# Last two batches dense, three sorted groups of two, and near latents copied from the gather table

## The chip, the cores and the metric

The kernel runs on one core of a Trainium2 chip. The metric is the device time of one execution in microseconds (us); lower is better. The kernel before takes 724.29 us (median of three runs, 724.17 to 724.37). Of the engines, TensorE (PE) multiplies, VectorE (DVE) and ScalarE (ACT) do elementwise work, GpSimd (POOL) does elementwise work and issues the indirect transfers, and SyncE (SP) issues all other transfers.

## What is computed

Eight batches of 256 tokens with 128 features pass three blocks, each followed by a residual sum and a layer norm:

```python
x = layernorm(x + attn(x))        # sparse attention: 96 keys per token, 64 local, 32 by index scores
x = layernorm(x + retention(x, ctx, ctx))   # 16 heads of 8, decay mask
x = layernorm(x + ffn(x))         # 8 experts of 128 -> 512 -> 128, top 2 of a softmax router
# attention values are latents: c_kv = x @ W_dkv (32 wide), gathered per token
# ffn: all_out[t, e] = relu(x W1[e] + b1[e]) W2[e] + b2[e];  y[t] = sum over top 2 of prob * all_out
```

(The reference has sequence length 128 and batch 2 as nominal constants, but takes both from its input: 8 x 256.) Everything is fp32.

## The kernel before

The five engines have programs of their own, written by one function `program` that walks through steps and slots and calls the same named pieces for every engine; each engine then does its share of a piece, in this order, and semaphores tie the engines together. A step is one batch: step n runs `stage_b` (attention of batch n, 16 query tiles), and beside it `stage_a` of batch n+1 (projections, index scores, key choice), `stage_c` of batch n-1 (output projection, layer norm, retention, layer norm) and `stage_d` of batch n-2 or n-1 (router). A step has 20 slots (`NS`). Step 8 has no attention left: it runs the end of `stage_c` of batch 7, its router, and the expert work that is still due. Steps 0 to 7 and step 8 are told by their first slot below.

**Experts, sorted.** Batches are put in groups. When all routers of a group are through, `tile_list` computes where each token goes (DVE), POOL scatters the tokens to DRAM with four indirect transfers per batch (`sorted_tokens`), and the group is worked in tiles of 128 rows of one expert each: `fetch` and `tile` load rows and the expert's weights (578 KB), PE turns the rows (`turn_rows`), multiplies by W1 (`first`) and W2 (`second`), SP stores the tile to DRAM (`expert_rows`). `collect` gathers each token's two rows back (four indirect transfers per batch, POOL), `summed` weighs and adds them (POOL), `means` and `normed` are the layer norm (DVE, ACT, POOL). A group has as many tiles as its worst case needs: `most_tiles`, 11 for one batch and 15 for two. Before, the groups are (0), (1,2), (3,4), (5,6): 56 tiles. `plan` puts a group's tile entries (k = -2 up to its number of tiles) on nine slots a step (`TILE_SLOTS`), from slot 6 of the step in which its list is made on; in step 8 they stand on `END_SLOTS`. So lists are made in steps 2, 4, 6 and 8, and the last group is worked wholly in step 8 (`g == ALONE`, with PSUM banks of its own).

**Experts, dense.** Batch 7 is not sorted: after step 8, `dense` runs all eight experts over its 256 tokens, weighs each result by the gate (zero for six experts of eight) and adds it on DVE. One such expert is called a unit here. Units 1 to 7 also carry the last group's `collect`, `summed`, `means` and `normed`.

**Near latents.** `weigh` multiplies attention weights with latents of keys near the query tile, `ckw`: 96 keys for each of six window positions, keys on partitions. Before, `stage_a` makes it with six matmuls (L991) beside the two that make the key table `ktab` (whose first 32 columns hold the same latents for all 256 tokens), and ACT copies it from PSUM (L1417).

**Order.** Each engine runs its queue in order. A wait for a semaphore holds all that stands behind it on its engine.

Of the kernel before, what the change touches and what calls it, by code (L numbers as in the profile page):

```python
# [47 lines left out]

def most_tiles(batches):
# [17 lines left out]
MEAN_LATE = 8  # L67
END_SLOTS = (0, 1, 2, 3, 7, 8, 9, 9.5, 10, 11, 11.5, 12, 13, 13.5, 14, 15, 15.5, 16, 17, 17.5, 18, 19)


def plan():
# [19 lines left out]
TILE_AT, GATHER_AT, SUM_AT, MEAN_AT, NORM_AT = plan()  # L91

# [122 lines left out]
def build(nc, io, out):  # L215
    ctx = ExitStack()
    with ctx:
# [110 lines left out]
        x2T = sb("x2T", [128, L])  # L328
# [6 lines left out]
        hs = qall[:, 1 - DENSE % 2, :].rearrange("p (u f c) -> p u f c", u=2, f=4)  # L335
        accd, gg = xr[:, 1 - DENSE % 2, :, :], sb("gg", [128, 2, NE])
# [19 lines left out]
        d_put = [sig(f"d_put{i}", 32, 1) for i in range(2)]  # L356
        d_lat = [sig(f"d_lat{i}", 96) for i in range(2)]
# [62 lines left out]
        own_ve, r_gate, e_ln = sig("own_ve", 0), sig("r_gate", 1), sig("e_ln", 1)  # L420
# [6 lines left out]
        def first_bank(g, t):  # L427
            return bH if g < ALONE else (bH, bG)[t % 2]

        def program(stage_a, stage_b, stage_c, stage_d, tile_list, fetch, tile, collect, summed, means, normed, dense, dense_end):  # L430

            listed = {GROUPS[g][0][-1] + 2: g for g in range(len(GROUPS))}
            for step in range(-2, NB + 1):
# [4 lines left out]
                for s in range(NS):  # L438
# [68 lines left out]
        def _(sp):  # L507
# [51 lines left out]

            def stage_b(s, i):  # L560
# [1493 lines left out]
```

## Time and profile before

| | us |
|---|---|
| median of three runs | 724.29 |
| profiled execution, whole | 720.47 |
| its span, first to last instruction | 718.7 |
| step 0 begins / step 8 begins | 40.5 / 599.7 |
| busy: PE, DVE, ACT, POOL | 590.9, 477.9, 365.8, 276.9 |

Steps are told apart by PE's first score matmul of a batch (L1042: 40.5, 100.1, 164.0, 234.0, 302.9, 378.5, 449.6, 527.0 us); batch 7 has no successor, so step 8 is put 2.5 us behind the output projection of batch 7 (597.2 us, L1128), which is where the next step begins in the steps before. PE's busy time is not PE at its peak, since matmuls overlap; the idle gaps and what ended them say more.

### The profile page before, as it was taken

What the parts mean: (1) busy time and instruction counts of PE and PEld (TensorE: products, weight loads), DVE (VectorE), ACT (ScalarE), POOL (GpSimd) and SP (SyncE); (2) the same over time, 40 slices, a digit from 0 to 9 for tenths busy, and PEclk for the clock granted to TensorE, in tenths of its full rate; (3) what the DMA queues carried; (4) which work ended last, traced back from release to release, by engine and by line L of the source; (5) the groups of instructions that cost most, each with busy time, mean ns of one, the idle gap of its engine ahead of it and who ended that gap; (6) DMA issues with size and microseconds to landing.
All of it is one profiled execution on the core that took longest, in us unless ns stands there. A gap on an engine that the chain in (4) does not pass through costs nothing.

```text
span 718.7 us, 22380 instructions
## 1 busy us (share of the span) xinstructions
PE 590.9 (82%) x8245; PEld 451.5 (63%) x8245; DVE 477.9 (67%) x1743; ACT 365.8 (51%) x1273; POOL 276.9 (39%) x441
## 2 busy tenths in 40 slices
PE   5479969987899899869897999789858996478794
PEld 4245745664568677636686778656646775278684
DVE  1948758967986797678867976788646773324334
ACT  4354645654555566454555665555435653235432
POOL 0406513802940184159601740389431001641062
PEclk9856787998799999976999999989988999679998
DMA  5110081030407341404163336042463331466751
GB/s 158 52 60 21 21 277 60 21 121 14 142 19 230 96 119 45 134 26 145 26 223 98 108 93 222 26 134 62 123 188 122 104 106 42 136 201 213 235 173 43
DMA packets 57251, 79.74 MB, mean 111 GB/s; under 512 B 9200, under 2 KB 45368, under 8 KB 55992
## 3 DMA queue, kind: packets, MB, share of 16 engines
q1 hardware_dynamic: 55352, 74.65, 34.0%
q0 software_dynamic: 1792, 3.67, 1.8%
q8 instruction: 66, 1.08, 0.6%
q14 instruction: 41, 0.34, 0.1%
HBM read 61.69 MB, written 10.32 MB: 100 GB/s over the span
## 4 chain that ended last, share of the span: by engine, by line
PE 37%; issue 12%; DVE 9%; POOL 8%; ACT 7%; another core or an unknown queue 1%; DMA 1%; SPq 0%; DVEq 0%; POOLq 0%; ACTq 0%
PE bH L1240 5%; PE bR L1257 5%; PE bG L1029 4%; PE bM L870 4%; PE bS L1048 2%; ACT qV L1503 2%; PE bM L1076 2%; PE bM L1071 2%; POOL gb L805 2%; PE bR L1162 2%; ACT ht L1535 2%; PE bC L1179 2%; PE bW L1257 2%; PE bG L1240 1%; PE bS L1045 1%
## 5 line engine op out<-in xcount | busy, mean ns | idle before, releaser
L1449 ACT ACTIVATE pp<-pp,nmx 128x224 f32<-128x224 f32 x96 | 46.6, 485 | 85.6 <-DVE nmx L1765 81.5
L1535 ACT ACTIVATE ht<-bH,wt 128x128 f32<-128x128 f32 x192 | 54.9, 371 | 40.5 <-PE bH L1240 40.5
L1772 DVE TENSOR_TENSOR gs<-bG,rank_t 96x512 f32<-96x512 f32 x96 | 65.4, 681 | 13.7 <-PE bG L1029 13.4
L1257 PE MATMUL bR<-wt,ht 128*128 128x128 f32 x328 | 50.6, 302 | 15.7 <-DVE taken L1912 12.9
L1835 DVE TENSOR_TENSOR sm<-bC,cst 128x512 f32<-128x512 f32 x64 | 43.5, 680 | 29.4 <-PE bC L1179 28.4
L1029 PE MATMUL bG<-oh,kspl 128*96 128x512 f32 x160 | 60.0, 458 | 0.0
L1240 PE MATMUL bH<-xt,wt 128*128 128x128 f32 x384 | 56.3, 293 | 3.8 <-DVE xt L1962 2.0
L1257 PEld LDWEIGHTS bR<-wt,ht 128*128 128x128 f32 x328 | 46.0, 211 | 21.0 <-issue 15.1
L1753 DVE TENSOR_SCALAR ppn<-pp,rls 128x224 f32<-128x224 f32 (+1 forms) x128 | 48.7, 381 | 14.8 <-PE bM L870 0.5
L763 POOL TENSOR_TENSOR r<-x,cst 128x256 f32<-128x256 f32 x8 | 5.9, 734 | 133.9 <-DVE x L1799 133.9
L1461 ACT COPY pts<-bM 128x256 f32<-128x256 f32 x96 | 35.3, 368 | 41.2 <-PE bM L870 33.1
L1240 PEld LDWEIGHTS bH<-xt,wt 128*128 128x128 f32 x384 | 52.3, 208 | 5.6 <-DVE xt L1962 2.7
L870 PE MATMUL bM<-cst,ppn 128*128 128x128 f32 (+1 forms) x224 | 50.6, 298 | 3.5 <-DVE ppn L1753 3.3
L1179 PE MATMUL bC<-qV,kS 128*128 128x512 f32 x64 | 36.4, 569 | 17.2 <-DVE sm L1835 10.5
L1076 PE MATMUL bM<-pts,vgs 128*32 128x8 f32 x3072 | 46.5, 182 | 0.0
L1071 PEld LDWEIGHTS bM<-pts,ckw 96*32 96x32 f32 x1024 | 21.1, 112 | 39.8 <-issue 38.9
L817 POOL DMA_INDIRECT sorted_tokens<-x,slot x28 | 30.0, 1070 | 40.8 <-DVE slot L1941 25.6
L1048 PE MATMUL bS<-gs,qall 96*32 96x128 f32 x768 | 43.9, 300 | 2.1 <-issue 0.3
L1765 DVE CUSTOM_DVE_ANT_0 pp<-bS,cst 128x224 f32<-128x224 f32 x96 | 36.3, 378 | 13.6 <-PE bS L1048 13.6
L1076 PEld LDWEIGHTS bM<-pts,vgs 128*32 128x32 f32 x3072 | 42.5, 118 | 0.0
L1045 PE MATMUL bS<-kd,qall 128*128 128x96 f32 x192 | 38.7, 286 | 3.9 <-DVE nmx L1765 3.8
L1503 ACT ACTIVATE qV<-bC,cst 128x512 fp32r<-128x512 f32 x64 | 38.7, 689 | 5.5 <-PE bC L870 4.1
(297 smaller groups left out, 1559.0 us busy)
## 6 DMA issues: line engine op xcount, KB each, us to landing
wt<-in_experts SPq DMA_DIRECT2D x64, 578.0 KB, 3.9
sidx<-far_slots SPq DMA_DIRECT2D x8, 1536.0 KB, 7.5
vstk<-gs SPq DMA_DIRECT2D x96, 64.0 KB
xs<-sorted_tokens SPq DMA_DIRECT2D x56, 64.0 KB
expert_rows<-ot SPq DMA_DIRECT2D x56, 64.0 KB, 3.5
sorted_tokens<-acc SPq DMA_DIRECT2D x11, 256.0 KB, 7.6
cst<-shape_constants SPq DMA_DIRECT2D x1, 1603.5 KB, 6.2
xn<-in_x SPq DMA_DIRECT2D x8, 128.0 KB, 6.8
```

Source lines behind the costliest of these rows:

```text
L870: return MM(dst, src, ident[lo:lo + n, lo:lo + n], is_transpose=True, start=True, stop=True)
L1029: last = MM(w[0:96, :], table, oh[:, pair % 2, kt, SLOTS * (tile % 2):SLOTS * (tile % 2) + SLOTS], start=(n == 0), stop=(n == len(products ...
L1048: last = MM(bS[32 * c:32 * c + 32, o + 96:o + SW], qall[0:96, p, 128 * tile + 32 * c:128 * tile + 32 * c + 32], gs[:, g % 2, 128 * c:128 * ...
L1076: last = MM(bM[32 * j:32 * j + 32, WEIGHED:WEIGHED + 32].rearrange("p (a q) -> p a q", a=2)[:, :, 4 * c:4 * c + 4], vgs[:, 32 * c:32 * c + ...
L1179: full(MM(w[:, :], kS[:, t, g, :], qV[:, g, :, :], start=True, stop=True))
L1240: last = MM(w[:, 128 * f:128 * f + 128], wt[:, t % NW, 128 * f:128 * f + 128], xt[:, t % 2, :], start=True, stop=True)
L1257: last = MM(w[:, 0:128], ht[:, t % 2, f, :], wt[:, t % NW, W2_AT + 128 * f:W2_AT + 128 * f + 128], start=(f == 0), stop=(f == 3))
L1449: AC(pp[:, s % 2, 0:w], bS[:, 0:w] if s < T0 else pp[:, s % 2, :], ACT.Exp, scale=1.0 if s < T0 else -1.0, bias=nmx[:, s % 2:s % 2 + 1], a ...
L1503: last = AC(qV[:, :, v, :], bC[:, :].rearrange("p (g c) -> p g c", g=4), ACT.Copy, scale=C("variant")[:, v:v + 1])
L1535: last = AC(ht[:, t % 2, f, :], w[:, 128 * f:128 * f + 128], ACT.Relu, bias=wt[:, t % NW, FF + f:FF + f + 1])
L1753: TS(ppn[:, t % 2, 0:w], pp[:, t % 2, 0:w], rls[:, t % 2:t % 2 + 1], None, ALU.mult).then_inc(s_nrm.sem, 1)
L1772: TT(gs[:, g % 2, :].rearrange("p (t j) -> p t j", j=FAR), bG[0:96, :].rearrange("p (t j) -> p t j", j=FAR), rank_t[:, :].rearrange("p (o ...
```

## The change

1. Groups are (0,1), (2,3), (4,5), 15 tiles each, 45 in all; lists are made in steps 3, 5 and 7. `END_SLOTS` holds 13 tile entries of the last group, at slots 0 to 11 of step 8; these use the separate PSUM banks (`alone`), the earlier ones of that group don't.
2. Batches 6 and 7 are dense: 16 units. Units 0 to 8 stand on slots 11.5 to 19 of step 8 (`DENSE_SLOTS`) beside the end of `stage_c` and the router of batch 7; the rest follows. Unit v's second half stands behind unit v+1's first, as before. `x2T`, `accd` and the gates get a place for each of the two batches.
3. After a group's last tile, `collect` stands 2 and 4 slots later for its two batches (2 and 6 before), `summed` 3 slots after that as before, `means` 5 (8 before), `normed` 6 (9 before).
4. The six matmuls and the ACT copy for `ckw` are gone. In slot 15, behind the load of `sidx`, SP issues eight transfers a batch from `ktab` to `ckw` (96, 96, 64, 32, 32, 64, 96 and 96 rows of 128 bytes). PE waits for them at slot 2 of the next step, ACT before it writes `ktab` again.

```diff
-GROUPS = tuple((b, most_tiles(b)) for b in ((0,), (1, 2), (3, 4), (5, 6)))
-DENSE = NB - 1
+GROUPS = tuple((b, most_tiles(b)) for b in ((0, 1), (2, 3), (4, 5)))
+DENSE = tuple(range(SORTED, NB))
...
-MEAN_LATE = 8
-END_SLOTS = (0, 1, 2, 3, 7, 8, 9, 9.5, 10, 11, 11.5, 12, 13, 13.5, 14, 15, 15.5, 16, 17, 17.5, 18, 19)
+SUM_LATE, MEAN_LATE, NORM_LATE = 3, 5, 6
+END_SLOTS = (0, 1, 2, 3, 4, 5, 6, 7, 8, 9, 9.5, 10, 11)
+DENSE_SLOTS = (11.5, 12, 13, 14, 15, 16, 17, 18, 19)
...
-            s += 2 + 4 * (n - GROUPS[g][0][0])
+            s += 2 + 2 * (n - GROUPS[g][0][0])
...
+                if s == 17:
+                    sp.wait_ge(a_free.sem, a_free.at(i.n, 10))
+                    sp.wait_ge(m_full.sem, m_full.at(i.n - 2, 17))
+                    for t, lo, hi, c, r in WINDOWS:
+                        sp.dma_start(ckw[r:r + hi - lo, i.par, c, :], ktab[lo:hi, t, 0:32]).then_inc(d_ck.sem, 16)
...
-                    for c in range(6):
-                        last = MM(w[0:96, 128 + 32 * c:160 + 32 * c], xT[:, 32 * c:32 * c + 96], wkv[:, 0:32],
-                                  start=True, stop=True)
...
+                    if s == 2:
+                        pe.wait_ge(d_ck.sem, d_ck.at(i.n, 16 * len(WINDOWS)))
...
+                    if not i.first:
+                        act.wait_ge(d_ck.sem, d_ck.at(i.n - 1, 16 * len(WINDOWS)))
                     copy(ktab[:, :, 0:32], kv[:, :, 0:32])
-                    act.wait_ge(m_full.sem, m_full.at(i.n - 2, 17))
-                    copy(ckw[:, p, :, :], w[0:96, 128:320].rearrange("p (c n) -> p c n", c=6))
...
-            for e in range(NE + 1):
-                dense(e)
...
+            for v in range(NE, UNITS):
+                dense_first(v)
+                if v > NE:
+                    dense_second(v - 1)
+                if v == NE + 2:
+                    dense_end(0)
+            dense_second(UNITS - 1)
+            dense_end(1)
```

How the order moves. PE at the begin of step 8, before (`bR`, `bH` and `bW` with `wt` are expert tiles, `xs` is the turn of a tile's rows, the rest is `stage_c` of batch 7):

```order
L1257 MATMUL bR<-wt,ht 128x128 x4
L1240 MATMUL bH<-xt,wt 128x128 x4
L870 MATMUL bC<-cst,rqn 128x128
L1257 MATMUL bR<-wt,ht 128x128 x4
L870 MATMUL bC<-cst,rqs 128x128 x4
L1179 MATMUL bC<-qV,kS 128x512 x4
L1162 MATMUL bR<-sm,cnm 32x128 x16
L870 MATMUL bC<-cst,rqs 128x128 x4
L870 MATMUL bM<-cst,xs 128x128
L1179 MATMUL bC<-qV,kS 128x512
```

The same place after:

```order
L919 MATMUL bC<-cst,rqn 128x128
L1287 MATMUL bG<-xt,wt 128x128 x4
L919 MATMUL bM<-cst,xs 128x128
L919 MATMUL bC<-cst,rqs 128x128 x4
L1302 MATMUL bW<-wt,ht 128x128 x4
L1287 MATMUL bH<-xt,wt 128x128 x4
L919 MATMUL bS<-cst,xs 128x128
L1227 MATMUL bC<-qV,kS 128x512
L1302 MATMUL bW<-wt,ht 128x128 x4
L1227 MATMUL bC<-qV,kS 128x512
```

Before, four retention scores (`qV,kS`) stand in a row with no tile between them, since the last group's rows are not there yet; after, tiles stand between them.

POOL in step 6 before, from the first collect on (`gb` is the gather, `acc` the sum):

```order
L805 DMA gb<-expert_rows,slot 128x128 x4
L746 TENSOR_TENSOR krest<-ktab,ktop 128x192
...
L837 TENSOR_TENSOR gb<-gb,v 128x512
L838 TENSOR_TENSOR acc<-gb 128x256
L839 TENSOR_TENSOR acc<-acc,x 128x256
L805 DMA gb<-expert_rows,slot 128x128 x4
L763 TENSOR_TENSOR r<-cn,cst 128x256
```

POOL in step 5 after, which has the same load (a list, two collects):

```order
L851 DMA gb<-expert_rows,slot 128x128 x4
L792 TENSOR_TENSOR krest<-ktab,ktop 128x192
...
L851 DMA gb<-expert_rows,slot 128x128 x4
L883 TENSOR_TENSOR gb<-gb,v 128x512
L884 TENSOR_TENSOR acc<-gb 128x256
L885 TENSOR_TENSOR acc<-acc,x 128x256
L883 TENSOR_TENSOR gb<-gb,v 128x512
```

The second gather has moved ahead of the first sum.

## Rows read from the trace of the kernel before

**Rows 1.** Stretches: length, busy us (instructions) PE PEld DVE ACT POOL, clock, DMA share, GB/s

```profile
100.10:164.00 63.90, 53.80 (x884) 36.91 (x883) 50.69 (x183) 34.77 (x123) 24.72 (x44) 0.89 0.32 106
164.00:234.00 70.00, 61.54 (x944) 45.04 (x944) 54.94 (x201) 38.86 (x139) 29.10 (x48) 0.88 0.34 104
234.00:302.90 68.90, 63.75 (x1010) 50.19 (x1009) 53.75 (x195) 42.74 (x151) 25.92 (x46) 0.98 0.33 98
302.90:378.50 75.60, 62.91 (x946) 45.77 (x945) 56.42 (x213) 39.52 (x141) 39.34 (x60) 0.86 0.35 105
378.50:449.60 71.10, 66.18 (x1036) 53.02 (x1036) 54.67 (x199) 44.79 (x159) 24.88 (x44) 0.98 0.42 130
449.60:527.00 77.40, 65.88 (x980) 48.88 (x978) 57.26 (x211) 40.14 (x148) 48.91 (x68) 0.93 0.34 101
527.00:599.70 72.70, 60.69 (x979) 48.62 (x975) 46.65 (x164) 35.60 (x135) 7.60 (x14) 0.93 0.38 113
599.70:629.90 30.20, 14.27 (x89) 10.21 (x89) 10.29 (x34) 7.96 (x20) 14.06 (x16) 0.71 0.31 98
629.90:677.60 47.70, 38.20 (x298) 35.53 (x299) 16.38 (x73) 18.59 (x67) 10.40 (x12) 0.90 0.69 216
677.60:709.10 31.50, 29.24 (x195) 26.51 (x193) 12.73 (x43) 13.82 (x36) 15.56 (x18) 1.00 0.47 142
709.10:718.70 9.60, 0.01 (x1) 0.00 (x0) 3.90 (x20) 0.81 (x4) 2.16 (x3) 0.63 0.14 41
```

**Rows 2.** Timeline (start, us, [idle before <- releaser]): wait for rows, two tiles' W1

```profile
626.49 0.48 PE L870 MATMUL bM<-cst,xs 128*128 128x128 f32 x1 [3.27 <-DMA xs<-sorted_tokens]
...
629.85 2.08 PE L1240 MATMUL bG<-xt,wt 128*128 128x128 f32 x8 [1.05 <-DVE xt L1962]
...
637.38 1.16 PE L1240 MATMUL bG<-xt,wt 128*128 128x128 f32 x8
```

**Rows 3.** Timeline, a tile's W2 and the W2 halves of two dense units

```profile
638.49 1.06 PE L1257 MATMUL bW<-wt,ht 128*128 128x128 f32 x8
...
685.09 1.95 PE L1305 MATMUL bW<-wt,qall 128*128 128x128 f32 x16
...
688.60 1.95 PE L1305 MATMUL bW<-wt,qall 128*128 128x128 f32 x16
```

**Rows 4.** Timeline of the begin of step 7, POOL and PE

```profile
534.07 1.57 POOL L848 TENSOR_SCALAR acc<-acc,fmv,fln 128x128 f32<-128x128 f32 x2 [9.90 <-DVE fln L1792]
...
538.22 0.45 PE L870 MATMUL bC<-cst,rqn 128*128 128x128 f32 x1 [3.46 <-POOL rqn L768]
```

**Rows 5.** Timeline, engines that wait while POOL issues indirect transfers

```profile
509.00 0.37 ACT L1461 COPY pts<-bM 128x256 f32<-128x256 f32 x1 [5.19 <-remote]
...
698.28 0.61 DVE L2006 SCALAR_TENSOR_TENSOR xr<-bW,gg,xr 128x128 f32<-128x128 f32 x2 [6.26 <-PE bW L1305]
```

**Rows 6.** Timeline of step 6: POOL's last query part and first sum, PE's score of tile 13

```profile
490.11 0.74 POOL L738 TENSOR_TENSOR qn<-g 128x256 f32<-128x256 f32 x1
...
502.38 0.79 POOL L839 TENSOR_TENSOR acc<-acc,x 128x256 f32<-128x256 f32 x1
...
505.47 0.36 PE L1045 MATMUL bS<-kd,qall 128*128 128x96 f32 x2
```

**Rows 7.** Groups by line: the matmuls that made `ckw` (busy us, mean ns, idle)

```profile
L991 PE MATMUL bW<-wkv,xT 128*96 128x32 f32 x96 | 9.3, 247 | 0.0
```

**Rows 8.** SP's load of `sidx`, PE's first use of `ckw`, small transfers

```profile
32.21 0.33 SPq L558 DMA_DIRECT2D sidx<-far_slots  x1
...
48.04 0.34 PE L1071 MATMUL bM<-pts,ckw 96*32 96x32 f32 x8
...
far_slots<-ja SPq DMA_DIRECT2D x8, 8.0 KB, 1.7
```

**Rows 9.** Timeline of the end: PE's last unit and the last layer norm

```profile
707.06 2.05 PE L1305 MATMUL bW<-wt,qall 128*128 128x128 f32 x16 [0.48 <-ACT qall L1564]
...
713.57 0.49 DVE L1780 BATCH_NORM_STATS2 fst<-xr 128x6 f32<-128x128 f32 x2 [1.19 <-POOL acc L848]
```

More of the change, by code:

```diff
@@ L80, in plan @@
     gather, first, second, third = {}, {}, {}, {}
-    for n in range(DENSE):
+    for n in range(SORTED):
         g = GROUP_OF[n]
-        if g < ALONE:
+        if g < LAST:
             step, s = ends[g]
-            s += 2 + 4 * (n - GROUPS[g][0][0])
-            for table, late in ((gather, 0), (first, 3), (second, MEAN_LATE), (third, MEAN_LATE + 1)):
+            s += 2 + 2 * (n - GROUPS[g][0][0])
+            for table, late in ((gather, 0), (first, SUM_LATE), (second, MEAN_LATE), (third, NORM_LATE)):
                 table[step + (s + late) // NS, (s + late) % NS] = n
@@ L91 @@
 TILE_AT, GATHER_AT, SUM_AT, MEAN_AT, NORM_AT = plan()
+ALONE = min(k for (step, _), (g, k) in TILE_AT.items() if g == LAST and step == NB)
 def constants():
@@ L476, in program @@
                         tile(*TILE_AT[step, s + 0.5], 1)
+                    if step == NB:
+                        for at_ in (s, s + 0.5):
+                            if at_ in DENSE_SLOTS:
+                                unit(DENSE_SLOTS.index(at_))
                     if (step, s) in GATHER_AT:
@@ new lines, in dense_second @@
+            def dense_second(v):
+                t = TILES + v
+                pe.wait_ge(e_h.sem, e_h.at(v, 2))
+                if v < 2:
+                    pe.wait_ge(t_out.sem, t_out.at(TILES - 1, 1))
+                else:
+                    pe.wait_ge(e_out.sem, e_out.at(v - 2, 1))
+                for r in range(2):
+                    for f in range(4):
+                        last = MM(bW[v % 2][:, 128 * r:128 * r + 128], hs[:, v % 2, f, 128 * r:128 * r + 128],
+                                  wt[:, t % NW, W2_AT + 128 * f:W2_AT + 128 * f + 128], start=(f == 0), stop=(f == 3))
+                last.then_inc(e_second.sem, 1)
@@ L1322, in normed @@
                 pass
-            program(stage_a, stage_b, stage_c, stage_d, tile_list, fetch, tile, collect, summed, means, normed, dense, dense_end)
+            program(stage_a, stage_b, stage_c, stage_d, tile_list, fetch, tile, collect, summed, means, normed, dense_first, dense_second, dense_end)
         @block.scalar
@@ L1904, in stage_d @@
                     router(i)
-                if s == 3 and i.n != DENSE:
+                if s == 3 and i.n not in DENSE:
                     dve.wait_ge(r_full.sem, r_full.at(i.n, 2))
@@ L2020, in _ @@
+            program(stage_a, stage_b, stage_c, stage_d, tile_list, fetch, tile, collect, summed, means, normed, dense_first, dense_second, dense_end)
             assert ov.k == own_va.per and oc.k == own_vc.per, (ov.k, oc.k)
```

277 lines of the change are left out of this document (143 added, 134 removed).

## The prediction

> **What bounds the kernel now.** I read the busy times by stretch first [rows 1]. No engine is full anywhere: in steps 1 to 7 PE is busy for 83% to 93% of a step, DVE for 64% to 79%. What a step costs is therefore the chain of waits through an in-order PE queue, and steps are to be compared with one another rather than engines: step 1 has neither tiles nor a list and takes 63.9 us; steps 3 and 5, with nine tile entries and no list, take 68.9 and 71.1; steps 2, 4 and 6, with a list, take 70.0, 75.6 and 77.4. So nine entries are worth some 5 to 7 us, and a list with eight scatters and eight gathers (step 6 against step 5) 6.3 us more.
>
> Second, the timeline where step 8 begins. The list of the last group is made there, POOL scatters its tokens, and PE turns the first rows only at 626.5 [rows 2]; in the 30.2 us up to 629.9 PE is busy for only 14.3, and the granted clock is 0.71, which is a mixture of the levels 1.2 and 2.4 GHz [rows 1]. PE stood idle before the clock fell and still runs at the lower one just after it: four matmuls of W1 take 2.08 us at 629.85 and 1.16 at 637.38 [rows 2]. This hole is the largest single loss in the kernel. Then come 15 tiles in 47.7 us, eight dense units in 31.5 and an end of 9.6 [rows 1], 119.0 us in all.
>
> Third, waits that the page names poorly. While POOL issues indirect transfers, the other engines stand still for some microseconds although their producers are done: ACT for 5.19 us up to 509.0, during the second gathers of step 6; DVE for 6.26 us up to 698.28, during those of the dense part [rows 5]. So the number of indirect transfers, and where they stand, has a price of its own.
>
> **The change, part by part.** All sums are made against the profiled execution, whose span is 718.7 us of its 720.47; the runs shown have a median of 724.29, and I carry the difference over to that.
>
> *Lists and tiles move by a step.* I price each step of the new kernel by the step of the old one that does the same work [rows 1]. Steps 0 and 1 don't change. Step 2 loses its list and its five entries and becomes a second step 1: 63.9 for 70.0. Step 3 gets a list of two batches and five entries, as step 4 had (75.6), without the sum and layer norm of batch 0 that stood there; I take 74.3, between step 2's 70.0 and 75.6, for 68.9. Step 4 becomes a step 5: 71.1 for 75.6. Step 5 becomes a step 6, list and both collects: 77.4 for 71.1, plus a new wait. Step 6 becomes a step 5: 71.1 for 77.4. Step 7 stays without `stage_a` but gets a list and two collects: 72.7 plus 6.3, less what falls away at its begin. There POOL held the layer norm of batch 2 until 534.1 and so PE's turn of `rqn` for 3.46 us [rows 4]; with the score behind it I count 4.5. That makes 74.5, between 67.7 and 79.
>
> The new wait in step 5: `means` stands three slots earlier, while the first sum now stands behind both gathers. In step 6 POOL's last query part ended at 490.8; four gathers (6.1 us there), the split of the table (2.0), four more gathers (5.1) and a sum (2.9) bring the sum to 507.2, where it ended at 503.2 before [rows 6]. DVE comes to `means` when slot 12 ends, about when PE takes tile 13's scores, 505.5 [rows 6]. DVE would stand 1.7 us, and behind it in its queue the maxima and products of the attention, for which PE and ACT wait: 79.1 for step 5. In step 7 POOL has no query parts, so its sums come about ten microseconds earlier and nothing waits.
>
> Steps 2 to 7: 63.9 + 74.3 + 71.1 + 79.1 + 71.1 + 74.5 = 434.0, against 435.7. A gain of 1.7, within -8 and +6.
>
> *Near latents.* Six matmuls go from each batch, 9.3 us of PE in all [rows 7], and a short copy of ACT. As the steps hang on chains, not all of it comes back: between 0 and 9.3 I take 3.5. What takes their place is eight issues by SP in slot 15, at 0.33 us each 2.6 us of SP [rows 8]. Behind them stand the next loads of x and ctx and one tile's weights, all fetched steps or tiles ahead; no `vstk` load stands there, since the last is issued in slot 14. PE wants the rows only in slot 2 of the next step, seven slots later. Closest is batch 0: `sidx` goes out at 32.2, the eight by 35, and PE uses `ckw` first at 48.0 [rows 8]. The trace has no copy from SBUF to SBUF of this size; the nearest, 8 KB to DRAM, lands after 1.7 us, and a like one issued just behind it too [rows 8]. I take no loss, with 2 us as the worst.
>
> The Trainium skill speaks against this part: "DMA: Bandwidth & Descriptors", section "Rules for kernel authors", says that many small transfers should be made one, since below 64 KB one pays mostly overhead. If overhead ran one after another at the 1.7 us just named, eight would take 13.6, land at 46 to 49, and batch 0 would wait up to 1 us once; no run here shows that yet. My sum would be up to 1 us longer by it.
>
> *Step 8.* The hole goes: the last group's rows are there since step 7, and tiles stand between the retention scores from slot 0 on. Step 8 then holds 12 tiles (18 before: three of the third group and 15) and 16 units for 8.
> - Tiles: 47.7 / 15 = 3.2 us each, which has the rest of `stage_c` in it, so 12 make 38. Below, with PE never waiting, a W1 with a turn at 1.11 (637.38 to 638.49 [rows 2, 3]) and a W2 at 1.06 at most make 26 for 12 tiles, and 6 of retention work with them 32; above, 44, if each of the 13 entries costs 3.2 and the chain of POOL and DVE ahead of `rqn` shows for 3 more.
> - Units: W2 halves start 3.51 us apart [rows 3], so 16 take 56.2. The 31.5 us of before are 3.4 more than eight of these; I put that down to the eight gathers there, which stay eight: 3.4 once.
> - The end of `stage_c` and the router of batch 7 now stand among the units: I estimate 2.5 us of PE work and 1.5 of waits, 4.
> - The end: PE's last unit ends at 709.1, but DVE can't begin the last layer norm before 713.6, since POOL still norms batch 6 [rows 9]. In the new kernel everything else is out by then, and the norm can begin 0.7 us behind PE: 5.9 instead of 9.6.
>
> Sum 38 + 56.2 + 3.4 + 4 + 5.9 = 107.5 for 119.0, a gain of 11.5, between 22 and -2 (44 + 63 + 4 + 9.6).
>
> **Sum.** 1.7 + 3.5 + 11.5 = 16.7 us. Span 702.0, and 724.29 - 16.7 = 707.6.
>
> **Rivals.**
> - *Step 8 gives back most.* PE works without a pause among DVE chains that now hold layer norms, router and gates beside the DVE work of the units; and if the units keep the 31.5 us for eight of before, they take 63. With 43 for tiles, step 8 takes 43 + 63 + 4 + 5.9 = 116, and the whole comes to 716. For it: gaps of DVE chains in the tile stretch (PE busy for 38.2 of 47.7). Against: the 31.5 have a cause that stands there once.
> - *Indirect transfers in a row.* Steps 5 and 7 each get 16 of them, in step 7 without anything between, and every engine stalls while they go out. I have priced 6.3 us for such a step. If each four cost the 5.2 us that ACT waited at 509 [rows 5], a step with 16 loses 20.8, that is 14.5 more, and two of them 29: 724.29 - 16.7 + 29 = 736.6, slower than before. It decides the sign from 8.4 us more per step. Against: step 6 held 16 as well and took 77.4.
> - *More gain.* All of the 9.3 us comes back, and tiles go at 2.7: 5.8 and 5.6 us more, 696.2.
> - *Nothing shows*: the transfers or the lists only change places and step 8 is as long as before: about 722 to 725.
>
> **How the numbers follow.** Forecast 0.58 (702 to 713), step 8 gives back 0.18 (713 to 722), more gain 0.12, no change 0.04, slower through the stalls 0.08. The range 698 to 722 holds the first two and half of the third. A measurement tells apart about 0.2%, 1.4 us; faster by more than that 0.88, within it 0.04, slower 0.08.
>
> **What would show it.** Step 2 near 64 and step 3 near 74; step 4 below 72; DVE idle before the layer norm's statistics in step 5 for one to two microseconds, ended by POOL; no gap over 3 us on PE in slots 0 to 8 of step 8, a granted clock near 1 there, and no wait for `xs`; units 3.5 us apart; about 6 us from PE's last matmul to the end; no PE wait for `ckw`. Wrong it would be if steps 5 and 7 take over 85 us, or if step 8 takes over 115.

## The result and the profile after

The kernel after takes 706.89 us (median of 9 runs, 704.99 to 711.47), the kernel before, beside it, 723.47 (10 runs, 717.23 to 725.6): a ratio of 0.9788, with a 95% interval of 0.9759 to 0.9818. The forecast, 707.6 for 724.29, is a ratio of 0.977.

The two profiled executions tell less of a gain: 711.04 us (span 709.2) after, 720.47 (span 718.7) before. The one lies 4.2 us above its kernel's median, the other 3.0 below. By steps:

| us | 0 | 1 | 2 | 3 | 4 | 5 | 6 | 7 | 8 |
|---|---|---|---|---|---|---|---|---|---|
| before | 59.6 | 63.9 | 70.0 | 68.9 | 75.6 | 71.1 | 77.4 | 72.7 | 119.0 |
| forecast | 59.6 | 63.9 | 63.9 | 74.3 | 71.1 | 79.1 | 71.1 | 74.5 | 107.5 |
| after | 59.0 | 63.4 | 64.0 | 73.2 | 69.2 | 88.0 | 67.5 | 83.1 | 101.4 |

These are the windows of the kernel after, steps 2 to 7 and then step 8 in three pieces; columns as in [rows 1], which they answer to.

```profile
162.80:226.80 64.00, 54.54 (x872) 37.56 (x871) 50.60 (x180) 34.39 (x123) 25.17 (x44) 0.87 0.18 50
226.80:300.00 73.20, 61.59 (x933) 44.87 (x932) 55.51 (x207) 39.02 (x139) 33.36 (x52) 0.86 0.31 91
300.00:369.20 69.20, 64.15 (x1025) 50.64 (x1024) 54.45 (x200) 44.15 (x159) 24.70 (x44) 1.00 0.47 142
369.20:457.20 88.00, 72.97 (x974) 55.40 (x973) 60.62 (x224) 41.83 (x151) 50.81 (x70) 0.83 0.36 107
457.20:524.70 67.50, 62.81 (x1017) 49.41 (x1016) 53.31 (x194) 43.51 (x157) 24.70 (x44) 1.00 0.41 122
524.70:607.80 83.10, 66.25 (x938) 48.33 (x935) 50.09 (x183) 31.63 (x125) 29.38 (x38) 0.79 0.34 97
607.80:645.00 37.20, 30.33 (x276) 27.11 (x276) 14.21 (x41) 19.87 (x61) 2.39 (x4) 1.00 0.75 228
645.00:690.00 45.00, 42.51 (x286) 39.14 (x286) 24.18 (x101) 20.91 (x58) 16.10 (x18) 1.00 0.52 160
690.00:709.20 19.20, 13.31 (x97) 12.50 (x96) 6.88 (x26) 5.42 (x15) 0.00 (x0) 0.95 0.19 65
```

Steps 2, 3, 4 and 6 came as forecast or shorter. The hole of step 8 is gone: the clock there is 0.95 to 1.00, where [rows 1] has 0.71 at its begin. But steps 5 and 7, which make a list and collect two batches, are the two with the lowest granted clock of these, 0.83 and 0.79, and nearly nine microseconds over their forecast each.

What happens in step 7 stands in four timelines. POOL (columns: start, us, engine, line, operation, tiles, and the idle time before with its releaser) scatters eight times, waits, gathers eight times in a row (0.3 us between two), and sums:

```profile
537.43 1.12 POOL L863 DMA_INDIRECT sorted_tokens<-x,slot  x1 [6.87 <-DVE slot L1992]
...
546.68 0.96 POOL L863 DMA_INDIRECT sorted_tokens<-x,slot  x1 [0.30 <-issue]
552.24 0.98 POOL L851 DMA_INDIRECT gb<-expert_rows,slot  x1 [4.60 <-DMA expert_rows<-ot]
553.53 0.96 POOL L851 DMA_INDIRECT gb<-expert_rows,slot  x1 [0.30 <-issue]
...
561.05 0.94 POOL L851 DMA_INDIRECT gb<-expert_rows,slot  x1 [0.30 <-issue]
562.01 1.07 POOL L883 TENSOR_TENSOR gb<-gb,v 128x512 f32<-128x512 f32 x1
```

ACT and DVE in the same stretch, each with nothing left out between its two rows:

```profile
553.19 0.19 ACT L1495 ACTIVATION_READ_ACCUMULATOR pp<-pp,nmx 128x1 f32 x1
562.14 0.37 ACT L1507 COPY pts<-bM 128x256 f32<-128x256 f32 x1 [8.77 <-remote]
...
553.67 0.34 DVE L1801 TENSOR_SCALAR ppn<-pp,rls 128x224 f32<-128x224 f32 x1
565.36 0.39 DVE L1813 CUSTOM_DVE_ANT_0 pp<-bS,cst 128x224 f32<-128x224 f32 x1 [11.35 <-PE bS L1094]
```

And PE, from the transposition that ACT's copy at 562.14 reads:

```profile
554.24 0.37 PE L919 MATMUL bM<-cst,ppn 128*128 128x128 f32 x1 [0.25 <-issue]
554.54 2.54 PE L1210 MATMUL bR<-sm,cnm 128*32 128x128 f32 x17
557.85 0.64 PE L1210 MATMUL bR<-sm,cnm 128*32 128x128 f32 x4 [0.78 <-issue]
559.26 0.67 PE L1210 MATMUL bR<-sm,cnm 128*32 128x128 f32 x5 [0.78 <-issue]
560.70 1.09 PE L1210 MATMUL bR<-sm,cnm 128*32 128x128 f32 x5 [0.76 <-issue]
562.15 0.39 PE L1210 MATMUL bR<-sm,cnm 128*32 128x128 f32 x1 [0.37 <-issue]
```

The transposition (`bM<-cst,ppn`) is over at 554.6. ACT, which waits for it, begins at 562.14, just behind POOL's last gather; the trace calls the releaser "remote", since nothing that ended then explains it. PE itself goes on with work that waits for nobody, but haltingly: its 32 retention matmuls come in groups with pauses of 0.76 to 0.78 us ("issue"), 1.4 us from one to the next, where POOL's gathers follow each other at 1.25. DVE and ACT begin nothing for 8.5 us, from 553.7 to 562.1. How long they stand differs between executions: at the same row, the kernel's repetition has two stretches of 5.9 and 4.3 us, the run with late norms (both below) two of 3.7 and 2.9. The clock in windows of step 7:

```profile
537.00:545.40 8.40, 6.51 (x62) 4.24 (x60) 6.40 (x20) 4.33 (x14) 6.15 (x6) 1.00 0.22 63
545.40:549.40 4.00, 0.00 (x0) 0.00 (x0) 0.60 (x2) 0.35 (x2) 1.92 (x2) 0.66 0.38 106
552.00:564.00 12.00, 8.29 (x84) 3.57 (x81) 1.86 (x6) 1.20 (x5) 9.45 (x11) 0.50 0.46 126
564.00:575.00 11.00, 11.00 (x182) 7.23 (x181) 6.82 (x19) 6.07 (x20) 3.15 (x4) 0.70 0.24 68
575.00:592.00 17.00, 16.36 (x335) 12.28 (x334) 13.92 (x52) 7.69 (x34) 0.45 (x1) 1.00 0.24 61
```

So the clock falls before the gathers: at the last of the scatters PE does nothing from 545.4 to 549.4, waiting for ACT, which begins 5.53 us after its last work, released by "remote" again. Through the gathers the clock stays at 0.50, the lower of the two levels. In the 11 us after them PE is never idle, and the clock is a mixture, 0.70, before it is 1.00 again.

In step 5 the gathers stand in two groups of four with 2.3 us between; DVE and ACT stand only 1.5 and 2.3 us there (up to 422.36 and 428.87), and something else is added. POOL's timeline behind the second sum:

```profile
429.59 0.72 POOL L885 TENSOR_TENSOR acc<-acc,x 128x256 f32<-128x256 f32 x1
439.45 1.65 POOL L894 TENSOR_SCALAR acc<-acc,fmv,fln 128x128 f32<-128x128 f32 x2 [9.13 <-DVE fln L1840]
441.06 0.73 POOL L809 TENSOR_TENSOR r<-cn,cst 128x256 f32<-128x256 f32 x1
```

PE's last scores of the step, its turn of the rotated keys, and DVE's two layer norm statistics there:

```profile
439.76 0.46 PE L1091 MATMUL bS<-kd,qall 128*128 128x96 f32 x2
...
445.15 0.63 PE L919 MATMUL bC<-cst,rks 128*128 128x128 f32 x4 [1.29 <-DVE rks L1719]
...
434.85 0.48 DVE L1828 BATCH_NORM_STATS2 fst<-acc 128x6 f32<-128x128 f32 x2
...
441.12 0.49 DVE L1828 BATCH_NORM_STATS2 fst<-acc 128x6 f32<-128x128 f32 x2 [0.18 <-POOL acc L894]
```

POOL waits 9.13 us for DVE's root of the first norm, and the rotation of the next batch's keys stands behind that norm in POOL's queue. From the last scores (439.8) to the next step (457.2) pass 17.4 us; in step 6 of the kernel before it was 11.4; in the kernel after's own steps 3, 4 and 6 it is 12.5, 12.5 and 10.8.

### The profile page after: what moved, and what is told of

It reads as the page before. It is cut to its first block, busy times and chain, and to the rows that moved or that the text cites. A ratio compares the mean times of both kernels' runs of the same rounds, so it can differ in the third digit from the quotient of the medians.

```text
span 709.2 us, 22130 instructions
## 1 busy us (share of the span) xinstructions
PE 594.3 (84%) x8149; PEld 450.1 (63%) x8149; DVE 481.4 (68%) x1746; ACT 362.9 (51%) x1253; POOL 265.0 (37%) x428
## 4 chain that ended last, share of the span: by engine, by line
PE 28%; issue 11%; POOL 10%; DVE 9%; ACT 6%; SPq 0%; DMA 0%; another core or an unknown queue 0%; DVEq 0%; POOLq 0%; ACTq 0%
PE bW L1352 4%; PE bH L1287 3%; PE bR L1302 3%; POOL gb L851 2%; PE bM L919 2%; PE bG L1075 2%; ACT qV L1549 2%; PE bH L1338 2%; PE bG L1338 2%; PE bM L1122 1%; PE bS L1094 1%; ACT ht L1581 1%; POOL sorted_tokens L863 1%; PE bM L1117 1%; PE bR L1210 1%
## 5 line engine op out<-in xcount | busy, mean ns | idle before, releaser
L809 POOL TENSOR_TENSOR r<-x,cst 128x256 f32<-128x256 f32 x8 | 5.8, 727 | 151.1 <-DVE x L1847 151.1
L1801 DVE TENSOR_SCALAR ppn<-pp,rls 128x224 f32<-128x224 f32 (+1 forms) x128 | 48.9, 382 | 14.5 <-PE bM L919 0.5
L1581 ACT ACTIVATE ht<-bH,wt 128x128 f32<-128x128 f32 x156 | 44.8, 376 | 21.5 <-PE bH L1287 21.5
L919 PE MATMUL bM<-cst,ppn 128*128 128x128 f32 (+1 forms) x224 | 52.1, 305 | 2.7 <-DVE ppn L1801 2.2
L1122 PE MATMUL bM<-pts,vgs 128*32 128x8 f32 x3072 | 48.0, 183 | 3.0 <-issue 2.9
L1227 PE MATMUL bC<-qV,kS 128*128 128x512 f32 x64 | 34.8, 544 | 16.4 <-DVE sm L1883 11.3
L1302 PE MATMUL bR<-wt,ht 128*128 128x128 f32 x264 | 39.4, 297 | 9.4 <-DVE taken L1963 9.3
L1287 PE MATMUL bH<-xt,wt 128*128 128x128 f32 x312 | 44.8, 290 | 1.8 <-DVE xt L2012 1.8
L1117 PE MATMUL bM<-pts,ckw 96*32 96x32 f32 x1024 | 39.9, 233 | 6.9 <-ACT ots L1516 6.6
L1302 PEld LDWEIGHTS bR<-wt,ht 128*128 128x128 f32 x264 | 36.4, 208 | 13.1 <-issue 10.8
L1287 PEld LDWEIGHTS bH<-xt,wt 128*128 128x128 f32 x312 | 41.2, 203 | 2.6 <-DVE xt L2012 2.2
L851 POOL DMA_INDIRECT gb<-expert_rows,slot x24 | 24.5, 1022 | 46.5 <-DMA expert_rows<-ot 40.0
```

The source lines that it names most:

```text
L919: return MM(dst, src, ident[lo:lo + n, lo:lo + n], is_transpose=True, start=True, stop=True)
L1117: last = MM(bM[32 * j:32 * j + 32, WEIGHED:WEIGHED + 32], near, pts[0:96, 0:128].rearrange("p (q a b) -> p b a q", a=2, b=4)[:, j, :, :], ...
L1122: last = MM(bM[32 * j:32 * j + 32, WEIGHED:WEIGHED + 32].rearrange("p (a q) -> p a q", a=2)[:, :, 4 * c:4 * c + 4], vgs[:, 32 * c:32 * c + ...
L1287: last = MM(w[:, 128 * f:128 * f + 128], wt[:, t % NW, 128 * f:128 * f + 128], xt[:, t % 2, :], start=True, stop=True)
L1302: last = MM(w[:, 0:128], ht[:, t % 2, f, :], wt[:, t % NW, W2_AT + 128 * f:W2_AT + 128 * f + 128], start=(f == 0), stop=(f == 3))
L1581: last = AC(ht[:, t % 2, f, :], w[:, 128 * f:128 * f + 128], ACT.Relu, bias=wt[:, t % NW, FF + f:FF + f + 1])
```

## The experiments

Theories as the expectations use them. **A**: rows of indirect transfers stop the other engines; A1, by about a microsecond for each transfer wherever it stands; A2, because they stand in a row. **B**: the norms, moved forward by the change, stand in POOL's queue ahead of the keys' rotation. **C**: chance of one execution. Step lengths by the profile of each run, each of one execution, with the time and its ratio to the kernel before; intervals are given where a verdict rests on them:

| us | 3 | 4 | 5 | 6 | 7 | 8 | time | ratio |
|---|---|---|---|---|---|---|---|---|
| again | 72.8 | 69.3 | 87.2 | 67.5 | 82.3 | 101.2 | 708.44 | 0.9815 |
| spread | 72.6 | 70.5 | 85.6 | 67.4 | 82.3 | 101.7 | 709.98 | 0.9841 |
| late norms | 72.8 | 70.3 | 78.7 | 69.8 | 78.3 | 103.2 | 703.02 | 0.9767 |
| plain gathers | 73.4 | 70.3 | 75.7 | 67.5 | 72.8 | 102.0 | 691.49 | 0.9598 |
| six matmuls | 74.8 | 71.1 | 85.9 | 69.4 | 80.2 | 102.3 | 713.70 | 0.9783 |
| only copies | 67.0 | 79.2 | 69.1 | 80.0 | 73.2 | 120.9 | 725.36 | 0.9975 |
| spread, late | 73.3 | 70.5 | 79.9 | 74.5 | 80.0 | 106.2 | 711.97 | 0.9748 |
| all plain | 70.5 | 70.5 | 76.3 | 68.7 | 70.6 | 100.3 | 685.14 | 0.9397 |
| second norm later | 73.0 | 70.3 | 80.2 | 69.6 | 78.0 | 106.3 | 703.87 | 0.9668 |
| singles | 72.2 | 70.5 | 76.3 | 69.6 | 76.2 | 104.5 | 699.91 | 0.9639 |
| moved | 73.5 | 70.5 | 72.1 | 74.5 | 69.9 | 108.4 | 698.78 | 0.9604 |
| paced | 72.5 | 69.2 | 73.4 | 72.7 | 69.2 | 111.3 | 695.17 | 0.9678 |

The kernel before varied between calls (medians 722.5 beside the first four, 727.1 beside the next four, 726.1 beside the three after them, 718.5 beside the last), so times are compared within a call, and otherwise steps.

**Again.** No edit.

> The changed kernel once more, for its own spread. If the length of steps 5 and 7 is the kernel's (theories A and B), they are again 86 to 90 and 81 to 85 us and the time is 705 to 709. If it was chance of the one profiled execution (rival C), one of them differs by over 4 us.

87.2 and 82.3: the two long steps are the kernel's, C is out.

**Spread.** The second gathers four slots behind the first; their sum, means and norm move along.

```diff
-            s += 2 + 2 * (n - GROUPS[g][0][0])
+            s += 2 + 4 * (n - GROUPS[g][0][0])
```

> One number changed: the second batch's four gathers come four slots behind the first's, as in the kernel before, not two, and its sum, means and norm move with them. Theory A (gathers in a row stop DVE and ACT, eight in a row longer than twice four): step 7 loses 3 to 5 of its 83.1 us, since its quiet stretch of 8.5 us falls into two of 2 to 3, and step 5 loses 1 to 3 of 88.0; in all 4 to 8 us, 699 to 703. Theory B (the norms, early in POOL's queue, hold up the rotations of the next batch) changes step 5 only through the second norm, by up to 3 us, and step 7 not at all: 704 to 707.

Not faster. The last scores of steps 5 and 7 did come 4.7 and 4.3 us earlier after the step's begin (65.8 and 62.9 us, for 70.5 and 67.2 in the kernel after), but from there to the next step it took 19.6 and 19.2 us. POOL's first norm stood ahead of the keys' rotation again, having waited 8.90 and 20.64 us for DVE: what the distance gave, the norms took.

**Late norms.** The offsets of the kernel before for means and norms.

```diff
-SUM_LATE, MEAN_LATE, NORM_LATE = 3, 5, 6
+SUM_LATE, MEAN_LATE, NORM_LATE = 3, 8, 9
```

> Only the means and the norms move, to 8 and 9 slots behind the gathers as in the kernel before; the gathers stay two slots apart. Theory B (in step 5 POOL's two norms, 7 us each, stand at 439.4 and 446.6 in the middle of the last retention steps, so that 17.5 us pass from the last scores to the next step, for 11.4 in the kernel before): step 5 loses 4 to 6 us, step 7 nothing, 701 to 703. Theory A alone: nothing changes in step 5, 706 to 708; a part of what step 5 gains may come back as a norm in step 6.

Its POOL timeline: the keys' rotation (L809) directly behind the sums at 429.85, the norm behind it.

```profile
429.17 0.72 POOL L885 TENSOR_TENSOR acc<-acc,x 128x256 f32<-128x256 f32 x1
429.85 0.76 POOL L809 TENSOR_TENSOR r<-cn,cst 128x256 f32<-128x256 f32 x1
...
441.11 1.59 POOL L894 TENSOR_SCALAR acc<-acc,fmv,fln 128x128 f32<-128x128 f32 x2 [8.74 <-DVE fln L1840]
```

Step 5 lost 8.5 us against the repetition, step 7 4.0, while steps 6 and 8 grew by 2.3 and 2.0; 703.02 for 708.44 in the same call, though the intervals of the two ratios overlap. B holds where its chain runs, behind the last scores. In step 5 it now takes 13.5 us from there to the next step, for 17.4 in the kernel after and 14.9 in the repetition; in step 7, where I had expected nothing, 12.6 for 15.8 and 14.5, as there too a norm had stood ahead of that rotation. The pair that shows it most is spread, above, and spread, late, below, which differ by these offsets alone: 19.6 and 12.8 us in step 5.

But not all of the 8.5 us of step 5 is B's. The ninth tile's scores, ahead of the first gather, already come 34.8 us after the step's begin, for 37.3 in the repetition, and up to there the order of every engine is the same in both kernels. Where these 2.5 us come from stays open, and so does what shortened the rest of the scores by 4.6.

**Plain gathers.** The sixteen gathers of steps 5 and 7 as plain transfers in the same queue; nothing else. The sums of batches 0 to 3 take the wrong rows by it.

```diff
-                        nc.gpsimd.indirect_dma_start(
-                            gb[:, n % NG, 2 * k + t, :], None, ys_dram[g][:, :],
...
+                        if g < LAST:
+                            r = 128 * (2 * k + t)
+                            nc.gpsimd.dma_start(gb[:, n % NG, 2 * k + t, :], ys_dram[g][r:r + 128, :]).then_inc(d_g[n % NG].sem, 16)
...
```

> The sixteen gathers of the first two groups are plain transfers of 128 consecutive rows, issued in the same places of POOL's queue, so the sums of batches 0 to 3 take the wrong rows; everything else is as in the changed kernel. It prices the indirect transfers by themselves. Theory A: the quiet stretches of DVE and ACT at the gathers (2.3 us in step 5, 8.5 in step 7) go, step 7 comes to 74 to 77 and step 5 to 82 to 85, in all 9 to 15 us, 692 to 698. If not the indirect transfers but what stands around them (sums and norms of POOL, theory B) makes the steps long: within 3 us of the changed kernel.

Steps 5 and 7, windows, and POOL's first norm in step 7:

```profile
371.40:447.10 75.70, 62.58 (x974) 47.19 (x973) 59.09 (x224) 41.14 (x151) 47.04 (x70) 0.95 0.39 113
...
514.60:587.40 72.80, 58.98 (x937) 45.48 (x934) 50.15 (x183) 31.36 (x125) 27.64 (x38) 0.91 0.38 112
...
570.05 1.64 POOL L898 TENSOR_SCALAR acc<-acc,fmv,fln 128x128 f32<-128x128 f32 x2 [15.40 <-DVE fln L1844]
```

17 us less than the repetition, more than expected: 11.5 in step 5 and 9.5 in step 7, while the other steps grew by 3.8 together. Here too a part of the gain was there ahead of the first gather, 2.9 us in step 5 and 2.2 in step 7. PE's matmuls are as many as in the kernel after (974 and 937), but busy for 62.58 and 58.98 us instead of 72.97 and 66.25: most of the loss was PE working slowly, at a clock of 0.83 and 0.79, where it now is 0.95 and 0.91. In step 7, where the scatters are still indirect, it is 1.00 from 546.1 to 560.0, right behind the gathers. At these gathers DVE and ACT no longer stand for over 2 us. So it is their being indirect (with the scattered rows that go with it), not their bytes or their place in POOL's queue, that stops the engines: theory A. By what way they cost as much in step 5, where DVE and ACT had stood for 2.3 us at most, is seen only as the lower clock and stays open. The norms stand early here too, and B is still there: in step 7 POOL waits 15.40 us for DVE, the keys' rotation (571.66) comes behind the last scores (570.36), and from these to step 8 it takes 17.0 us, for 12.6 with the late norms; in step 5 it is 14.9 for 13.5. No run has plain gathers and late norms together, so whether the two gains add up is not shown.

**All plain.** The scatters, and the gathers of step 8, in the same way; tiles and sums take the wrong rows by it. The scatters' line:

```diff
-                            nc.gpsimd.indirect_dma_start(
...
+                            r = 128 * (4 * (n - GROUPS[g][0][0]) + 2 * k + t)
+                            nc.gpsimd.dma_start(xs_dram[g][r:r + 128, :], x2[:, n, t, :]).then_inc(d_sent.sem, 16)
```

> All 48 indirect transfers (scatters of steps 3, 5 and 7, gathers of steps 5, 7 and 8) are plain transfers of consecutive rows in the same places, so tiles and sums take the wrong rows. With the sixteen gathers alone plain it took 691.5. If scatters stop the engines as gathers do (theory A), another 2 to 4 us in each of steps 3, 5 and 7 and 2 to 3 in step 8 go: 678 to 685. If only gathers do: 688 to 690, step 8 alone shorter.

At the upper end of the time that A expected: steps 3, 7 and 8 lose another 2.9, 2.2 and 1.7 us, step 5 nothing (76.3 for 75.7). So eight scatters cost 2 to 3 us in two steps and nothing in a third, less than the eight gathers of steps 5 and 7; and the eight gathers of step 8, among the dense units, cost 1.7.

**Six matmuls** and **only copies**: the near latents back in the kernel after, and alone in the kernel before.

```diff
+                    for c in range(6):
+                        last = MM(w[0:96, 128 + 32 * c:160 + 32 * c], xT[:, 32 * c:32 * c + 96], wkv[:, 0:32],
...
-                        sp.dma_start(ckw[r:r + hi - lo, i.par, c, :], ktab[lo:hi, t, 0:32]).then_inc(d_ck.sem, 16)
```

> The changed kernel with the near latents made as before, by six matmuls and a copy of ACT each batch, and without the eight transfers: what is left is the grouping alone. The prediction's step (3.5 us for the transfers, half or less of PE's 9.3): 709 to 713. If all of the 9.3 us comes back: 715 to 717. If the transfers are hidden or cost what they save: 706 to 709.

> The kernel before with nothing changed but the near latents, copied by eight transfers. The prediction's step (3.5 us): a ratio to the kernel before near 0.995. All of it: 0.987. Nothing: 1.000. Each of steps 0 to 6 holds one batch's six matmuls (1.2 us of PE), so the gain, where there is one, is some 0.4 to 1.2 us a step and not in one place.

(The diff is that of the first; the second is the reverse edit in the kernel before.) Alone the copies are worth 0.25% (0.9975, interval 0.9951 to 0.9998), 1.8 us; with the grouping no difference can be told (0.9783, interval 0.9715 to 0.9851, beside 0.9788). By steps they save 1.6 to 2.0 us in six that have no gathers (steps 1, 3 and 5 of only copies: 62.3, 67.0, 69.1 for 63.9, 68.9, 71.1; steps 3, 4 and 6 of the kernel after: 73.2, 69.2, 67.5 for 74.8, 71.1, 69.4) and in five others from 1.2 us to nothing, two of them growing by up to 0.5. Of the 1.9 of step 4 more than one may be chance: that step, the same in all runs that have the copies in the kernel after, took 69.2 or 69.3 us in three of them and 70.3 to 70.5 in eight. In the steps with gathers it is the other way round: 79.2 and 80.0 for 75.6 and 77.4, and 88.0 and 83.1 for 85.9 and 80.2. Each is one execution, and why the stops grow there stays open.

**Spread, late.** Both offsets of the kernel before together.

```diff
-SUM_LATE, MEAN_LATE, NORM_LATE = 3, 5, 6
+SUM_LATE, MEAN_LATE, NORM_LATE = 3, 8, 9
...
+            s += 2 + 4 * (n - GROUPS[g][0][0])
```

> Collects, means and norms of the first two groups at the offsets of the kernel before (second gathers four slots behind, means 8 and norms 9 slots behind the gathers), all else as changed. Theory A and B together (gathers in a row are dearer than twice four, and norms must stay behind the keys' rotation): better than with the late norms alone (703.0), since the quiet stretches shorten by 1 to 3 us in each of steps 5 and 7: 698 to 702. Theory B alone: 702 to 704, the distance of the gathers does not count. Second norms then fall into the next step (6 and 8), where they may cost up to 2 us.

Not so: steps 5 and 7 stay at 80, and steps 6 and 8, into which the second norms now fall, take 4.7 and 3.0 us more than with the late norms alone. The distance of four slots gains nothing here.

**Second norm later.** With late norms, means and norm five slots later for the second batch of each group.

```diff
+            for table, late in ((gather, 0), (first, SUM_LATE), (second, MEAN_LATE + 5 * i), (third, NORM_LATE + 5 * i)):
```

> As with the late norms (means and norms 8 and 9 slots behind the gathers), but the second batch's of each group another five slots later, behind the rotation of the next step's queries. There step 6 took 69.8 us for 67.4, with the second norm at 448.7 just ahead of that rotation, and step 8 103.2 for 101.4. If that norm is the reason (theory B, once more): step 6 67 to 68.5, step 8 101 to 102.5, 3 to 4 us less than with the late norms alone, some 699 to 701. If not: as with the late norms, 703.

Refuted: step 6 took 69.6 us, step 8 even 106.3. POOL waited 13.97 us for DVE ahead of the norm at 466.64, and now the parts of the next key table stood behind it: the norm had moved from one chain to another. What the 2.3 us of step 6 are stays open.

**Singles.** One gather in each of slots 7 to 14, without a wait; means and norms late, the second ones in the next step, as in the run before.

```diff
+            for j in range(4):
+                gather[step + (s + j) // NS, (s + j) % NS] = (n, j)
```

> Late norms, second norms behind the next rotation, and the sixteen gathers of steps 5 and 7 issued one in each slot (slots 7 to 14) instead of four and four in a row. Theory A1 (each indirect transfer stops the engines for its own 1 us, wherever it stands): steps 5 and 7 stay at 77 to 80 us. Theory A2 (what costs is the row: semaphores of the other engines arrive only when it ends, so that a single one costs a fraction): steps 5 and 7 come near the plain transfers' 75.7 and 72.9, and the time to 692 to 697.

Only half a test: nothing holds POOL to the slots, and in step 7, where it has no other work, six of the eight stood in a row (DVE and ACT still for 7.5 us there). In both steps at least the last two stood apart; step 5 took 76.3 and step 7 76.2. What the move of the norms gave and what the spacing gave is not separated here.

**Moved.** With late norms, the gathers a step on; the sums follow, and in step 8 the means and norms two slots less late.

```diff
+            s += 2 + 2 * (n - GROUPS[g][0][0]) + (20 if g == 0 else 15)
+            for table, late in ((gather, 0), (first, SUM_LATE), (second, MEAN_LATE - 2 * g), (third, NORM_LATE - 2 * g)):
```

> Late norms, and the sixteen gathers of the first two groups moved a step on: from step 5 into step 6, which has no list, and from step 7 into slots 2 and 4 of step 8. If a row of gathers costs the same wherever it stands: step 5 falls to 67 to 70 and step 6 rises to 77 to 80, step 7 falls to 70 to 73 and step 8 rises to 107 to 112, in all 701 to 706. If it is dear only behind a list's scatters or among the chains of the retention: step 8 rises by under 4 us, in all 696 to 700.

Windows of its steps 5 to 8:

```profile
369.50:441.60 72.10, 60.67 (x974) 46.02 (x973) 55.87 (x208) 40.47 (x147) 33.79 (x52) 0.98 0.37 107
441.60:516.10 74.50, 66.46 (x1017) 51.16 (x1016) 55.67 (x204) 43.44 (x159) 40.40 (x60) 0.98 0.43 131
516.10:586.00 69.90, 57.17 (x936) 44.37 (x933) 47.69 (x172) 31.73 (x123) 15.28 (x22) 0.90 0.35 100
586.00:694.40 108.40, 88.07 (x658) 80.56 (x657) 47.97 (x183) 46.60 (x137) 34.85 (x40) 0.97 0.53 167
```

Steps 5 and 7 fall to 72.1 and 69.9, steps 6 and 8 rise to 74.5 and 108.4. Eight gathers thus cost about 7 us in step 6 (67.5 without) as in step 8 (101.4 without): with the sums and norms that go with it, the row has its price in both places. (In the dense part gathers were cheaper, 1.7 us by all plain.) Step 8 follows the first branch of the expectation, step 6 rises by less, and the time lies in the band of the second. Still the four steps save 5.1 us together against the late norms alone (78.7, 69.8, 78.3 and 103.2): a list and its gathers were dearer in one step than in two. This is the best supported of the faster versions: 698.78 us, ratio 0.9604 (0.9568 to 0.9640), below the interval of the kernel after (0.9759 to 0.9818), though on another chip than the repetition.

**Paced.** The same two steps, but one gather in each slot, with a wait of POOL ahead of each; sums, means and norms follow.

```diff
+                    if step < NB:
+                        pool.wait_ge(s_max.sem, s_max.at(step, s))
+                    else:
+                        pool.wait_ge(t_out.sem, t_out.at(tile_no(*TILE_AT[place]) - 1, 1))
```

> The gathers moved into steps 6 and 8, and issued one in each slot with a wait of POOL ahead of each (in step 6 for the maxima of the tile before, in step 8 for the expert tile before), so that they really stand apart; the attempt without waits left them in a row wherever POOL had nothing else to do. Theory A1 (each transfer stops the engines for its own 1 us): steps 6 and 8 as with the move alone, 74.5 and 108.4, and the ratio to the kernel before about 0.960. Theory A2 (the row costs, since the other engines' semaphores come only at its end): no stretch of DVE and ACT over 2 us is left at these gathers, step 6 comes to 69 to 71, step 8 to 102 to 105, and the ratio to 0.948 to 0.954. A wait that holds up POOL's other work would show as a longer tail of step 6 or as PE waiting for a rotation.

POOL's gathers in step 6: where POOL was late itself they still stood in a row (482.52 to 485.06), and the last three stood apart.

```profile
482.52 0.98 POOL L865 DMA_INDIRECT gb<-expert_rows,slot  x1 [0.35 <-POOL kstk L806]
483.80 0.95 POOL L865 DMA_INDIRECT gb<-expert_rows,slot  x1 [0.30 <-issue]
485.06 0.95 POOL L865 DMA_INDIRECT gb<-expert_rows,slot  x1 [0.30 <-issue]
489.16 1.23 POOL L865 DMA_INDIRECT gb<-expert_rows,slot  x1 [3.15 <-DVE nmx L1827]
...
493.55 0.99 POOL L865 DMA_INDIRECT gb<-expert_rows,slot  x1
...
497.19 0.99 POOL L865 DMA_INDIRECT gb<-expert_rows,slot  x1
```

DVE and ACT began nothing from 482.5 to 486.8, at the row; at the three single ones no such stretch of over 1.5 us is left. Step 6 took 72.7 for 74.5. In step 8 the stretch from the output projection to the router's logits, which holds the eight gathers, took 57.9 us (579.2 to 637.1), for 61.2 with the row (moved, 583.5 to 644.7) and 54.4 without them (the kernel after, 605.3 to 659.7): that speaks for A2, a single gather costing about half. But the dense part behind it took 6.2 us more than with the row: DVE had stood 5.84 us, up to 636.75, at the gathers of the last group, and PE then stood 3.96 for weights whose buffer DVE had to free. The expectation of A2 for the sum is missed. 695.17 and a ratio of 0.9678 (0.9646 to 0.9710) don't show it faster than moved.

## Why the prediction was right, and where it was not

**The sum.** 707.6 lies inside what was measured, but by a balance of errors, which is luck. Against the forecast span of 702.0 the profiled 709.2 is 7.2 longer: step 5 +8.9, step 7 +8.6, and the 3.5 of the near latents, which I had counted beside the steps; on the other side step 8 -6.1, step 6 -3.6, step 4 -1.9, step 3 -1.1, and 1.1 from steps 0 and 1. The medians hit nevertheless, since the two profiled executions lie apart from theirs by just as much (4.2 and 3.0): luck too.

**Lists and tiles move by a step: the step that failed** is the price of steps 5 and 7, 79.1 and 74.5, which took 88.0 and 83.1; step 5 passes the 85 that I had named as the mark of being wrong. I had priced a list with two collects at the 6.3 us that step 6 of the kernel before showed. The rival had the mechanism, indirect transfers in a row, or a good part of it, and the threshold, 8.4 us more for each step; 8.9 and 8.6 came, and the sign held only because the rest came out shorter. My argument against it, that step 6 had held sixteen too, left out the new offsets: with those of before (spread, late) the two steps took 79.9 and 80.0. So in step 5 the miss goes with the early means and norms beside the gathers (78.7 with the late norms alone), though 2.5 us of it stand ahead of the first gather and have no known cause; in step 7 the norms account for some 3 to 5 of 8.6 us (80.0 and 78.3). What is left there is the row of eight gathers, which the plain ones show to be dearer than the 6.3 us I took. The two waits by which I had seen the stops, 5.19 and 6.26 us, hold 0.8 and 2.0 us in which the producer still worked (PE until 504.59 and 694.06).

**The new wait** was put on the wrong engine. I expected DVE to stand 1.7 us for POOL's sum ahead of the norm's statistics (the terms add up to 506.9, not 507.2, so 1.4; and the second four gathers had taken 4.8, not 5.1); at 434.85 they begin without a pause. POOL waits instead, 9.13 us for DVE, with the next keys' rotation behind it. For step 7 I wrote that nothing waits; POOL waits 24.24 us there ahead of the first norm, and the late norms gave back 4 us.

**The other steps.** Step 2 took 64.0 for 63.9, step 3 73.2 for 74.3, step 4 69.2 for 71.1, step 6 67.5 for 71.1. Pricing a step by the one that did the same work held where no gather stood in it. By the run with six matmuls, 1.6 and 1.9 us of what steps 3 and 6 came out shorter are the near latents, and 0.6 to 1.9 of what step 4 did.

**Near latents.** 3.5 forecast, 1.8 (0.1 to 3.6) measured alone. For batch 0, the closest, these are SP's eight issues and PE's first use, which waits for nothing:

```profile
32.49 5.09 SPq L600 DMA_DIRECT2D ckw<-ktab  x8
...
48.50 0.34 PE L1117 MATMUL bM<-pts,ckw 96*32 96x32 f32 x8
```

Each issue took 0.6 us, not 0.33, and each landed after 4.2 us (2.6 to 6.0), not 1.7; so all eight are there by 37.58 + 6.0 = 43.6. The rule of the Trainium skill ("DMA: Bandwidth & Descriptors", section "Rules for kernel authors"), that small transfers pay mostly overhead, agrees with 4.2 us for at most 12 KB, where the 578 KB of an expert's weights landed after 3.9. But the overheads overlap, and the microsecond for batch 0 was not paid.

**Step 8.** 101.4 for 107.5. Its terms in the timelines of PE and DVE: the first unit, two late units, the last unit's sum, the last norm:

```profile
640.74 1.03 PE L1338 MATMUL bH<-x2T,wt 128*128 128x256 f32 x4
...
694.61 0.61 DVE L2056 SCALAR_TENSOR_TENSOR xr<-bW,gg,xr 128x128 f32<-128x128 f32 x2 [2.14 <-PE bW L1352]
...
698.13 0.61 DVE L2056 SCALAR_TENSOR_TENSOR xr<-bW,gg,xr 128x128 f32<-128x128 f32 x2 [2.14 <-PE bW L1352]
...
703.35 0.61 DVE L2056 SCALAR_TENSOR_TENSOR xr<-bW,gg,xr 128x128 f32<-128x128 f32 x2 [1.10 <-PE bW L1352]
...
706.28 0.60 DVE L2072 TENSOR_SCALAR xr<-xr,fmv,fln 128x128 f32<-128x128 f32 x2
```

Twelve tiles, with what stands among them, took 32.9 us (607.8 to 640.74), not 38 (two of their W1 stand just ahead of 607.8, some 2 us): 2.7 each for 3.2, at a clock of 1.00 where [rows 1] has 0.90, and near my lower bound of 32. Units stand 3.52 us apart and took 62.6 with the gathers and the router among them, for 63.6. The end is 5.9 us, as forecast: the last norm no longer waits for POOL. No gap of PE of over 3 us stands there.

## What to carry to other kernels

An indirect transfer issued by POOL costs the other engines time even when nobody waits for its data; eight in a row stopped DVE and ACT for up to 8.5 us, with PE at the lower clock all the while, so count them, and keep rows of them away from each other. When an operation is moved forward in an in-order queue, look at what stands behind it and not only at who waits for it: a norm that was early, and waited for another engine, held up the next batch's rotation by about 11 us, and with it the next step, by 1 to 7 us in the pairs above. A total that fits proves little: compare it step by step.

## What the runs showed of the hardware

Two things were new to me. While POOL issued eight indirect gathers in a row, ACT began up to 7.5 us after the record of the producer that it waited for had ended (554.6 to 562.14), and PE's own issue paused 0.76 to 0.78 us in a rhythm near POOL's; at plain transfers in the same places of the same queue neither was seen. By what path the one slows the other, no run here tells. And eight small transfers, 4 to 12 KB each, overlapped: 5.1 us to issue, 4.2 to land.
